# An LSTM, state-space and attention layer on eight cores: another form of the LSTM's warming steps, and two B rows broadcast earlier

**Trace summary.** The page is one execution under the profiler, slowest core; times in us unless marked ns, Lnnn a source line. Parts: engine busy times, 40 slices in busy tenths (PEclk is TensorE's granted clock), DMA queues, the critical chain, the costliest instruction groups (busy, mean ns, idle before and its releaser), DMA issues. The chain is left out here.

```text
span 747.0 us, 16738 instructions; the slowest of 8 cores (728.7 to 747.0 us)
## 1 busy us (share of the span) xinstructions
PE 592.1 (79%) x6000; PEld 356.7 (48%) x6000; DVE 552.5 (74%) x1141; ACT 426.5 (57%) x1172; POOL 270.2 (36%) x287
## 2 busy tenths in 40 slices
PE   5978899999939898986757878787777965465998
PEld 2545578998834332432212433225353223353887
DVE  3976678888855889899997989999763686554633
ACT  1477777777743756665843445562657965432431
POOL 0300011111111199886966879892130000000432
PEclk9978799999978999997978999999875877575999
DMA  8320000000010000000000000000692700000000
GB/s 227 94 86 2 3 4 4 4 4 4 4 43 7 0 0 0 1 0 0 1 0 0 0 1 1 0 1 0 129 310 106 249 0 1 0 0 3 1 1 15
DMA packets 12926, 24.53 MB, mean 33 GB/s; under 512 B 3232, under 2 KB 7840, under 8 KB 12832
## 3 DMA queue, kind: packets, MB, share of 16 engines
q1 hardware_dynamic: 12832, 23.34, 10.8%
HBM read 23.07 MB, written 0.26 MB: 31 GB/s over the span
## 5 line engine op out<-in xcount | busy, mean ns | idle before, releaser
L1158 POOL TENSOR_TENSOR hc<-hh,cb 128x512 f32<-128x512 f32 x126 | 164.3, 1320 | 64.4 <-DVE hh L1324 56.1
L942 PE MATMUL ps_y<-hc,ident 128*128 128x512 f32 x256 | 142.9, 655 | 23.3 <-POOL hc L1158 22.0
L1049 ACT ACTIVATE ps_a<-dt,a_neg 128x512 f32<-128x512 f32 x128 | 86.9, 689 | 51.2 <-DVE hh L1324 48.0
L942 PEld LDWEIGHTS ps_y<-hc,ident 128*128 128x128 f32 x256 | 47.8, 205 | 88.8 <-POOL hc L1158 71.7
L471 POOL TENSOR_TENSOR hf<-og,tc 128x62 f32<-128x62 f32 (+2 forms) x66 | 21.0, 318 | 161.1 <-ACT tc L455 115.9
L1324 DVE TENSOR_TENSOR_SCAN hh<-ps_a,state,bx 128x512 f32<-128x512 f32 x64 | 78.0, 1266 | 0.3 <-DVE bx L1276 0.2
L1324 DVE TENSOR_TENSOR_SCAN hh<-ps_a,bx 128x512 f32<-128x512 f32 x64 | 74.8, 1205 | 1.9 <-ACT ps_a L1049 1.6
L1276 DVE TENSOR_TENSOR bx<-uu,ps_r 128x1536 f32<-128x1536 f32 x31 | 54.1, 1746 | 18.4 <-ACT b L1041 18.0
L373 PE MATMUL ps_o<-h,wq 128*128 128x32 f16 (+3 forms) x1216 | 48.6, 178 | 0.0
L406 PE MATMUL ps_if<-h,wq 128*128 128x64 f16 (+1 forms) x1024 | 41.0, 194 | 5.3 <-DVE h L501 1.1
L1041 ACT ACTIVATE b<-ps_r 128x512 f32<-128x512 f32 x31 | 18.5, 597 | 46.5 <-PE ps_r L836 46.5
(11 more groups left out here) (443 smaller groups left out, 1423.7 us busy)
## 6 DMA issues: line engine op xcount, KB each, us to landing
g_h<-in_h1T SPq DMA_DIRECT2D x1, 4096.0 KB, 25.8
g_h<-in_h2T SPq DMA_DIRECT2D x1, 4096.0 KB, 18.2
w_f<-in_w_f SPq DMA_DIRECT2D x2, 1024.0 KB, 14.0
w_ada<-in_w_ada SPq DMA_DIRECT2D x1, 1536.0 KB, 7.3
xT<-in_xT SPq DMA_DIRECT2D x2, 512.0 KB, 8.4
wx<-in_Wx SPq DMA_DIRECT2D x2, 512.0 KB, 9.2
wh<-in_Wh SPq DMA_DIRECT2D x1, 1024.0 KB, 10.3
w_in<-in_w_in SPq DMA_DIRECT2D x1, 1024.0 KB, 7.2
```

The source lines that it names most:

```text
L942: nc.tensor.matmul(ps_y[:, c, :], ident[:, :], hc[:, c, :], start=False, stop=n == DS - 1, skip_group_check=True).then_inc(S["y"], 1)
L1049: nc.scalar.activation(ps_a[:, i % 2, :], dt[:, j, c, :], ACT.Exp, scale=a_neg[:, c, n:n + 1]).then_inc(S["ab"], 1)
L1158: nc.gpsimd.tensor_tensor(hc[:, c, :], hh[:, r % 2, c, :], cb[:, r % 3, :], ALU.mult).then_inc(S["hc"], 1)
```

**Timings so far.**

- time, median of 3 runs (lowest to highest): 744.12 us (743.92 to 744.34)
- the profiled execution's own time: 748.8 us
- its span, slowest core (all cores): 747.0 us (728.7 to 747.0)
- PE busy: 592.1 us (79%)
- DVE busy: 552.5 us (74%)
- ACT busy: 426.5 us (57%)
- POOL busy: 270.2 us (36%)
- LSTM inputs: up to about 46 us
- LSTM recurrence: about 47 to 214 us
- state-space part, chunk change: about 391 us

**Reference program.**

```python
def _L0_cond_ref(x, h0, Wx, Wh, b):              # LSTM, 256 wide, 1024 tokens, batch 2
    xW = jnp.einsum('ntd,dg->ntg', x, Wx) + b
    def step(carry, xw_t):
        prev_h, prev_c = carry
        a = xw_t + prev_h @ Wh
        i = jax.nn.sigmoid(a[:, :Hdim]);  f = jax.nn.sigmoid(a[:, Hdim:2 * Hdim])
        o = jax.nn.sigmoid(a[:, 2 * Hdim:3 * Hdim]);  g = jnp.tanh(a[:, 3 * Hdim:])
        next_c = f * prev_c + i * g
        next_h = o * jnp.tanh(next_c)
        return ((next_h, next_c), next_h)

def _mamba_forward(...):                          # 512 inner channels, 16 states
    A_bar = jnp.exp(dt[..., None] * A)
    Bx = dt[..., None] * Bp[:, :, None, :] * xc[..., None]
    def step(h, inp):
        a, bx, c = inp
        h = a * h + bx
        y = jnp.sum(h * c[:, None, :], axis=-1)
        return (h, y)

x = x + mamba(lstm(x, cond_1024, ...), ...)
x = x + glu_ffn(hyperbolic_attention_block(x, cond_1024, ...), ...)
```

**Modification.** In the 24 inexact steps, h is made from `og` in SBUF as (o + 1) * tanh(c), in place of a copy of o's gate that ScalarE wrote to PSUM; the projections' identity and the gates' scale carry the missing power of two. The 16 warming steps behind them are no longer computed as the final ones are (40 products, 24 of 64 columns and 16 of 32, two reductions on VectorE, two tanh), but as three products of 32 columns for each tile summed in PSUM (48 products, one tanh for i, f and g, no reduction); the product of the low halves is left out there. In the state-space part, the B rows 17 and 18 are issued on TensorE ahead of the sums of (row 15, tile 3) and (row 16, tile 2).

```diff
+GEXP = HEXP - 1
 # lstm_inputs, vector
+                V.tensor_scalar(ident_g[:, :], ident[:, :], kk[:, 0:1], 2.0 ** -GEXP, ALU.mult, ALU.mult).then_inc(scaled, 1)
 # lstm, run
-            cheap = 0 if again else CHEAP
+            cheap, full = (0, 0) if again else (CHEAP, WARM)
+            light = max(cheap - 1, 0)
 # tensor
-                            nc.tensor.matmul(out[:, :, own], ident_s[:, :], ...
+                            nc.tensor.matmul(out[:, :, own], (ident_s if i >= cheap else ident_g)[:, :], ...
-                    if i < cheap:
+                    if i < full:
                         projections(plain[g]["ifg"], 0, 3)
...
-                    if i and both(i - 1):
-                        pe.wait_ge(X["h"], 1 + i - max(cheap, 1))
                     if i < cheap:
                         short(plain[g]["ifg"], 0, 3, 0, 0, True).then_inc(X["sums_if"], 1)
                         projections(plain[g]["o"], 3, 1)
                         short(plain[g]["o"], 3, 1, 0, 0, True).then_inc(X["sums_o"], 1)
+                    elif i < full:
+                        for w in range(2):
+                            short(plain[g]["ifg"], 0, 3, 0, w, False)
+                        pe.wait_ge(X["h"], i - light)
+                        short(plain[g]["ifg"], 0, 3, 1, 0, True).then_inc(X["sums_if"], 1)
+                        for v, w in ((0, 0), (0, 1), (1, 0)):
+                            last = short(plain[g]["o"], 3, 1, v, w, v == 1)
+                        last.then_inc(X["sums_o"], 1)
                     else:
+                        if i:
+                            pe.wait_ge(X["h"], i - light)
 # scalar
-                    if i < cheap:
+                    if i < full:
                         act.wait_ge(X["sums_if"], i + 1)
                         nc.scalar.activation(gates[:, u, 0:3, :, seg], plain[g]["ifg"]..., ACT.Tanh, scale=scale)
...
-                    nc.scalar.activation(og_p[g][:, :, own], og[:, :, seg], ACT.Copy, scale=HALF, bias=HALF).then_inc(X["ogp"], 1)
+                    if both(i):
...
+                        nc.scalar.activation(og_p[g][:, :, own], og[:, :, seg], ACT.Copy, scale=HALF, bias=HALF).then_inc(X["ogp"], 1)
 # vector
-                    V.tensor_tensor(h16[:, 1 - i % 2, :, 0, seg], og_p[g][:, :, own], tc[:, :, seg], ALU.mult).then_inc(X["h16"], 1)
+                    if both(i):
+                        V.tensor_tensor(h16[:, 1 - i % 2, :, 0, seg], og_p[g][:, :, own], tc[:, :, seg], ALU.mult).then_inc(X["h16"], 1)
+                    else:
+                        dve.wait_ge(X["o_gate"], i + 1)
+                        V.scalar_tensor_tensor(h16[:, 1 - i % 2, :, 0, seg], og[:, :, seg], 1.0, tc[:, :, seg],
+                                               ALU.add, ALU.mult).then_inc(X["h16"], 1)
 # mamba, tensor
+    AHEAD = {DS: 3, DS + 1: 2}
-                    if r + 1 < ROWS:
+                    if r + 1 < ROWS and r not in AHEAD:
                         b_row(r + 1)
                     for c in range(CI):
+                        if c == AHEAD.get(r + 1):
+                            b_row(r + 2)
```

More of the change, by code:

```diff
@@ L116, in parts_of, with lstm_inputs @@
     return top(xw[:, :, :, :]), top(rest[:, :, :, :]), low[:, :, :, :]
-def lstm_inputs(nc, sems, A, xw, rest, low, wq, gate_scale, ident, ident_s, raw_copies, prepare, diagonals, w_in, copies):
+def lstm_inputs(nc, sems, A, xw, rest, low, wq, gate_scale, ident, ident_s, ident_g, raw_copies, prepare, diagonals, w_in, copies):
     with ExitStack() as stack:
@@ L269, in _ @@
                                 ALU.mult, ALU.add).then_inc(chain, 1)
-                V.tensor_scalar(gate_scale[:, :].bitcast(I32), pow2[:, :], 1.0, -float((13 + HEXP) << 23),
-                                ALU.mult, ALU.add).then_inc(chain, 1)
-                dve.wait_ge(chain, 7)
+                for col, e in ((0, 13 + HEXP), (1, 13 + HEXP - GEXP)):
+                    V.tensor_scalar(gate_scale[:, col:col + 1].bitcast(I32), pow2[:, :], 1.0, -float(e << 23),
+                                    ALU.mult, ALU.add).then_inc(chain, 1)
+                dve.wait_ge(chain, 8)
                 dve.wait_ge(ident_loaded, 16)
                 V.tensor_scalar(ident_s[:, :], ident[:, :], kk[:, 0:1], None, ALU.mult).then_inc(scaled, 1)
+                V.tensor_scalar(ident_g[:, :], ident[:, :], kk[:, 0:1], 2.0 ** -GEXP, ALU.mult, ALU.mult).then_inc(scaled, 1)
                 for lo, hi, half in ((0, 4, 1), (4, 6, 0), (6, 8, 1)):
@@ L277, in _ @@
                                     sc[:, half:half + 1], None, ALU.mult).then_inc(scaled, 1)
-                dve.wait_ge(scaled, 4)
+                dve.wait_ge(scaled, 5)
                 V.tensor_copy(wq[:, 0, :, :], ws[:, :, :]).then_inc(split, 1)
@@ L285, in _, with lstm @@
                 dve.wait_ge(parted, len(PAIRS))
-def lstm(nc, sems, A, xw, rest, low, wq, gate_scale, ident_s, hist, a_neg, differs, adaT):
+def lstm(nc, sems, A, xw, rest, low, wq, gate_scale, ident_s, ident_g, hist, a_neg, differs, adaT):
     GS = SEG // 2
@@ L329, in lstm @@
         ps_ada = s.ps("ps_ada", [P, BANK])
-        unscale = nc.scalar.alloc_register("unscale")
+        unscale, unscale_g = nc.scalar.alloc_register("unscale"), nc.scalar.alloc_register("unscale_g")
         init, made = s.sem("l_init"), s.sem("l_made")
@@ L347, in run @@
             halves = [(i, i + first, g) for i in range(LEN - first) for g in range(2)]
-            cheap = 0 if again else CHEAP
+            cheap, full = (0, 0) if again else (CHEAP, WARM)
+            light = max(cheap - 1, 0)
             def both(i):
-                return i >= cheap - 1
+                return i >= light
             @block.tensor
@@ L364, in projections @@
                         for m, part in enumerate(parts if i >= cheap else parts[:2]):
-                            nc.tensor.matmul(out[:, :, own], ident_s[:, :], part[:, token, KD * q0:KD * (q0 + width), at],
+                            nc.tensor.matmul(out[:, :, own], (ident_s if i >= cheap else ident_g)[:, :], part[:, token, KD * q0:KD * (q0 + width), at],
                                              start=m == 0, stop=False, skip_group_check=True)
@@ L377, in _ @@
                     if i:
-                        pe.wait_ge(*((X["pre_if"], i - cheap) if i > cheap else (X["if_gate"], i)))
-                    if i < cheap:
+                        pe.wait_ge(*((X["pre_if"], i - full) if i > full else (X["if_gate"], i)))
+                    if i < full:
                         projections(plain[g]["ifg"], 0, 3)
@@ L382, in _ @@
                         projections(exact[g]["if"][:, 0], 0, 2)
-                        if i > cheap:
-                            pe.wait_ge(X["pre_g"], i - cheap)
+                        if i > full:
+                            pe.wait_ge(X["pre_g"], i - full)
                         projections(exact[g]["g"][:, 0], 2, 1)
@@ L419, in _ @@
                     act.reg_load(unscale, gate_scale[0:1, 0:1].bitcast(I32))
+                    act.reg_load(unscale_g, gate_scale[0:1, 1:2].bitcast(I32))
                     nc.scalar.activation(a_neg[:, :, :], a_neg[:, :, :], ACT.Exp).then_inc(made, 1)
@@ L426, in _ @@
                     u, X, (seg, own) = i % 2, S[g], columns(j, g)[0:2]
-                    if i < cheap:
+                    scale = unscale if i >= cheap else unscale_g
+                    if i < full:
                         act.wait_ge(X["sums_if"], i + 1)
                         nc.scalar.activation(gates[:, u, 0:3, :, seg], plain[g]["ifg"][:, :, own].rearrange("p (q k) s -> p q k s", k=KD),
-                                             ACT.Tanh, scale=unscale).then_inc(X["if_gate"], 1)
+                                             ACT.Tanh, scale=scale).then_inc(X["if_gate"], 1)
@@ L431, in _ @@
                     else:
-                        act.wait_ge(X["pre_if"], i + 1 - cheap)
+                        act.wait_ge(X["pre_if"], i + 1 - full)
                         nc.scalar.activation(gates[:, u, 0:2, :, seg], pre[:, 0:2 * KD, seg].rearrange("p (q k) s -> p q k s", k=KD),
-                                             ACT.Tanh, scale=unscale).then_inc(X["if_gate"], 1)
-                        act.wait_ge(X["pre_g"], i + 1 - cheap)
+                                             ACT.Tanh, scale=scale).then_inc(X["if_gate"], 1)
@@ L436, in _ @@
+                        act.wait_ge(X["pre_g"], i + 1 - full)
                         nc.scalar.activation(gates[:, u, 2, :, seg], pre[:, 2 * KD:3 * KD, seg], ACT.Tanh,
-                                             scale=unscale).then_inc(X["g_gate"], 1)
+                                             scale=scale).then_inc(X["g_gate"], 1)
                     act.wait_ge(X["sums_o"], i + 1)
[L439 to L442, removed]
@@ L443, in _ @@
-                    nc.scalar.activation(og[:, :, seg], plain[g]["o"][:, :, own], ACT.Tanh, scale=unscale).then_inc(X["o_gate"], 1)
```

(49 more changed lines are left out.)

**Predicted.** Bounds: ScalarE, VectorE and group order in inexact steps; the chain, then TensorE, in warming steps; VectorE around the chunk change. Terms 0.3 - 1.4 - 4.5 = -5.6 us gave 738.5 us, range 735.5 to 741.5 us.

**After the run.** The kernel now needs 0.55% less time.

The changed kernel takes 738.59 us (median of 5 runs) against 743.92 us (median of 5; the first three gave 744.12 us), a ratio of 0.9945 with a 95% interval of 0.9921 to 0.9970. The profiled execution took 737.49 us, with a span of 735.7 us on its slowest core.

The account below looks back on a forecast made before the run.

Parts of the forecast that it names:

- Chunk change: State-space part, B rows 17 and 18 issued earlier: most of VectorE's 5.0 us idle time should stay gained, 4.5 us taken.
- Inexact steps: The 24 inexact LSTM steps: the dropped PSUM copy lay in idle time and h costs VectorE about the same, no gain.
- Input stage: Before the LSTM: the added identity and scale lengthen VectorE's unbroken work by about 0.3 us.
- Warming steps: The 16 steps behind the inexact ones: TensorE becomes the limit, half steps without ada 1.74 to 1.60 us; 1.4 us less overall.
- The feared 30 ns: Warming steps, strongest opposite case: products over 30 ns each, half steps 1.95 us (+6.7 us), chunk gain swallowed, 750 us; slower: 0.02.
- at most a small loss: The 16 warming half steps with a product for ada: about 0.2 us, hidden before, comes on top; no gain or 0.05 us loss.

**Why the prediction was right, and where two of its terms missed.**

The forecast was 738.5 us and 738.59 us came. The main cause of the gain is the chunk change: with the two B rows issued earlier and nothing else changed, the kernel took 0.9929 of the time of before (0.9911 to 0.9946; 739.46 against 744.96 us). With the LSTM's two parts alone it took 0.9993 (0.9975 to 1.0011). What the LSTM adds to the gain is thus seen in the times of its stages and not in those of the whole kernel.

- *Chunk change, forecast 4.5 us less; 4.9 us measured.* VectorE had idled 1.54 and 3.49 us (core 1) for the B rows of rows 17 and 18, which stood on TensorE's in-order queue behind sums that they do not need; between each broadcast and VectorE lies ScalarE's copy of the row, 0.60 us. Row 16 to 18 took 19.15 us before and 14.25 us after, and the rows behind (19 to 31) took 87.2 and 86.5 us. VectorE set the pace there, so nearly all its idle time was worth its length. The forecast had kept 0.5 us back for GpSimd and the sums behind. What some cores do give back is another thing: on 2 of 8 cores the rows behind took 89.1 to 89.2 us, with a mean granted clock of 0.84 against 1.00 in the step from row 21 to row 22; why it falls there was not tested.
- *Inexact steps, forecast no gain; none.* 46 half steps took 49.64 us in both kernels. The copy that was dropped had run in ScalarE's idle time, which grew from 0.24 to 0.50 us per half step; with the copy put back they took 49.63 us.
- *Input stage, forecast 0.3 us more.* VectorE's work from the first scaled identity to the last low part took 25.71 us before and 25.89 us after, so about 0.2 us more.
- *Warming steps, forecast 1.4 us less; the LSTM became 3.65 us shorter.* The mechanism was right, TensorE is the limit in the new form, but the term was too small. Without ada's products a half step fell from 1.775 to 1.553 us (26.62 and 23.30 us for 15), where the forecast had 1.74 and 1.60. It had read the old one off a single half step of 1.74 us, while most took 1.75 us and one of the 15 took 2.08 us, and it had put TensorE's work at 1.60 us where 1.54 us were measured. The feared 30 ns for each of the 48 products did not come: 36 of them took 0.90 us, 25 ns each. In the other 16 half steps TensorE also makes one product each for the conditioning input (ada). There the forecast of at most a small loss was right: 28.28 to 28.57 us for 16. With ada's products moved into the final steps those 16 took 25.1 us: TensorE's work for ada had been hidden before the change and was exposed by it. The passages into and out of these steps and the final steps account for another 0.6 us of the gain (-0.42, +0.38 and -0.58 us).
- *Behind the LSTM, not in the forecast at all: 2.75 us more.* The sum held no term for the stretch between the LSTM and the first row (51.95 to 54.70 us), whose work was not touched. TensorE waits 2.0 to 3.2 us between the first and the second product of the state-space part, which it did not before. Eight unused products ahead of the jump took the wait away (52.55 us), and 160 unused products in a kernel with the old LSTM brought it about (1.8 to 2.5 us on all eight cores). It depends on where the instructions lie, not on the work of the new steps.

The forecast's term for the LSTM thus missed in two places, a gain put 2.2 us too small and a loss of 2.75 us behind it overlooked, and the two cancelled almost entirely (forecast 1.4 us less, measured 0.9 us less). The closeness of the total is partly luck; the chunk change, which carries it, was read correctly.

What TensorE waits for there is most likely its own instructions. In all 40 core traces of the five kernels with the wait, a read of 16.5 KB on the instruction queue q8 starts 0.5 to 1.9 us after the first product, and the second product starts 2.2 to 2.9 us after that read. Where 8 unused products shift the program, a read starts there too and no product waits for it. This is a match in time and place; no run changed the read itself.

The Trainium skill, page "Advanced Engine Details and Errata", section "ISA Cache", gives the instruction cache of an engine as 32 KB (128 KB on TensorE), in lines of 16 KB with 256 instructions each. The traces agree with the size of a line: queue q8 moved 0.84 MB in 51 packets before (16.5 KB each). A shift by 8 products removed the wait, as it would if the end of a line lay just behind the jump's target.

**What to carry to other kernels.**

On an in-order queue look at the places where the steady pattern changes (a chunk, a first row): a small instruction behind long ones that it does not need can idle the pacing engine for several microseconds, and moving it gives back nearly that idle time. Before shortening a chain, add up the work of the engine that will pace it next, with the small side work that was hidden there so far (here ada's products, 3.5 us). And when instructions are added ahead of a jump, compare the first instructions behind it in both traces: a new "issue" wait may be one of position, which a few filler instructions move.

**What the runs showed of the hardware.**

- TensorE waited 1.5 to 3.2 us with no releaser shown, one product behind the target of a jump, on all eight cores of the five kernels whose state-space part began at one place of its program, and on no core of the other three; 8 small products ahead of the jump (0.34 us for all) removed it. A read of 16.5 KB of instructions started 2.2 to 2.9 us before the waiting product each time.
- Float16 products of 32 columns with a new 128x128 weight each went through at 25 ns apiece (36 in 0.90 us), those of 64 columns at 29 ns (24 in 0.70 us, in the kernel before), both at a granted clock of 1.00: in these two sizes the number of products counts more than their columns.
- The granted clock of one short stretch differed between cores of one run: 0.84 in the step from row 21 to row 22 on two cores of the changed kernel, which then took 10.7 to 10.8 us, and 1.00 on the other six, which took 9.1 us.
